# Two mixture-of-experts stages: the down-projection turned round, fed by split halves of the hidden tile, with weights streamed in per expert

## What was changed

In both stages the down-projection is turned round: the weights, now split into high and low f32r halves, are the stationary side, and the hidden tile, split too, streams 512 tokens in each of three products per chunk; the output has channels as rows. POOL copies the gelu tile to its high half, and VectorE subtracts to get the low half. Gates are stored to DRAM and read back as rows spread over the partitions; VectorE multiplies by them and sums the experts of a turn in SBUF, and TensorE turns the sum back once a turn. Weights no longer lie in SBUF: the first expert tiles come at the stage's start and the others during the first units, through two raw buffers, split by ScalarE (high) and POOL (low). Inputs are split a turn at a time, the units are unrolled, and the shared experts come first. Memory allocation is rearranged to make room (not shown).

```diff
-    for n in ("up_w", "down_w"):
-        w[n] = k.sb(n, [P, 8, 512], F32, k.layer1)
+        w[n] = k.sb("w_" + n, list(k.d[n].shape), k.d[n].dtype, k.layer1 if n == "L1_router" else k.attention1)
     for n in first:
         w[n] = k.sb("w_" + n, list(k.d[n].shape), k.d[n].dtype, k.layer0)
     for n in ("gate", "up", "down"):
@@ -152,7 +156,7 @@
         ones = k.sb("ones128", [P, P], ctx=local)
         spec = k.sb("fourier_ab", [P, 2, P], ctx=local)
         sa_b = k.sb("sa_bcast", [P, P], ctx=local)
-        k.later_loaded, k.big_loaded, raw_loaded = k.sem("later_loaded"), k.sem("ffn1_loaded"), k.sem("raw_loaded")
+        k.later_loaded, raw_loaded = k.sem("later_loaded"), k.sem("raw_loaded")
         summed, spectra, mixed = k.sem("setup_summed"), k.sem("setup_spectra"), k.sem("setup_mixed")
         prepared = k.sem("setup_prepared")
         with nc.Block() as block:
@@ -226,8 +230,6 @@
     sp.dma_start(w["lens_int"][:], k.d["lens"].partition_broadcast(P)).then_inc(k.later_loaded, 16)
     for n in k.later:
         sp.dma_start(w[n][:], k.d[n]).then_inc(k.later_loaded, 16)
-    for n in ("up_w", "down_w"):
-        sp.dma_start(w[n][:], k.d["L1_" + n]).then_inc(k.big_loaded, 16)
...
+    k.attention1.close()
...
+    UPS, DOWNS, XTS, GATES, BACK = (2, 3, 6, 0), (4, 5), (0, 7), 1, 7
+    NU, ND, NG = len(UPS), len(DOWNS), 3
     KINDS = 2 if bias else 1
+    ORDER = list(range(RE, E)) + list(range(RE))
+    UNITS = [(i, e) for i in range(TURNS) for e in ORDER]
+    ROUTED = [n for n, (i, e) in enumerate(UNITS) if e < RE]
+    EARLY, RAW = 2, 2
+    row_of_gates = nc.dram_tensor(f"{tag}_gate_rows", [GP, TURNS * N], F32).ap()
...
+        x_high, x_low = sb("x_high", [P, 2, N], F32R, c=KINDS), sb("x_low", [P, 2, N], F32R, c=KINDS)
+        raw = sb("raw", [P, 2, 512], c=RAW)
+        first_high, second_high, first_low, second_low = (sb(n, [P, E, 512], F32R) for n in ("first_high", "second_high", "first_low", "second_low"))
+        h, h_high, h_low = sb("h", [P, 4, N], c=2), sb("h_high", [P, 4, N], F32R, c=2), sb("h_low", [P, 4, N], F32R, c=2)
...
+        gate_row = sb("gate_row", [P, N], c=NG)
+        acc, scaled = [flat(above[:])[:, j * N:(j + 1) * N] for j in range(2)], flat(tie[:])[:, 0:N]
...
+            @block.sync
+            def _(sp):
+                def load(at):
+                    if at >= RAW:
+                        sp.wait_ge(w_low, 2 * (at - RAW) + 2)
+                    for j, source in enumerate((raw_first, raw_second)):
+                        sp.dma_start(raw[at % RAW][:, j, :], source[:, ORDER[at], :]).then_inc(raw_in[at % RAW], 16)
+
+                for at in range(RAW + EARLY + 1):
+                    load(at)
+                sp.wait_ge(gT_r, 1)
+                for j in range(TURNS):
+                    sp.dma_start(row_of_gates[:, j * N:(j + 1) * N], gateT[j * GP:(j + 1) * GP, :]).then_inc(stored, 16)
+                sp.wait_ge(stored, 16 * TURNS)
+                for n, (i, e) in enumerate(UNITS):
+                    if n >= 1 and n + RAW + EARLY < E:
+                        load(n + RAW + EARLY)
+                    if e >= RE:
+                        continue
+                    m = ROUTED.index(n)
+                    if m >= NG:
+                        sp.wait_ge(done, ROUTED[m - NG] + 1)
+                    sp.dma_start(gate_row[m % NG][:], row_of_gates[e, i * N:(i + 1) * N].partition_broadcast(P)).then_inc(rows_in[m % NG], 16)
+
+            def lows(pool, at):
+                e = ORDER[at]
+                for j, (high, low) in enumerate(((first_high, first_low), (second_high, second_low))):
+                    pool.wait_ge(w_high, 2 * at + j + 1)
+                    nc.gpsimd.tensor_tensor(low[:, e, :], raw[at % RAW][:, j, :], as_f32(high[:, e, :]), ALU.subtract).then_inc(w_low, 1)
...
-                with pool.Fori(0, E) as e:
-                    pool.wait_ge(w_high, e + 1)
-                    of = lambda x: flat(x[:, bass.ds(e, 1), :])
-                    nc.gpsimd.tensor_tensor(of(first_low), of(first), as_f32(of(first_high)), ALU.subtract).then_inc(w_low, 1)
+                for at in range(EARLY):
+                    lows(pool, at)
+                for n in range(len(UNITS)):
+                    for c in range(4):
+                        pool.wait_ge(act_r, 4 * n + c + 1)
+                        if n >= 2 and c == 0:
+                            pool.wait_ge(dn_ps, n - 1)
+                        nc.gpsimd.tensor_copy(h_high[n % 2][:, c, :], h[n % 2][:, c, :]).then_inc(high_r, 1)
+                    if n + EARLY < E:
+                        lows(pool, n + EARLY)
...
+            def split(v, order, j):
+                tt, ts = nc.vector.tensor_tensor, nc.vector.tensor_scalar
+                v.wait_ge(xT_r, j + 1)
+                if j >= 2:
+                    v.wait_ge(up_ps, 4 * E * (j - 1))
...
+            def low_halves(v, n):
+                for c in range(4):
+                    v.wait_ge(high_r, 4 * n + c + 1)
+                    nc.vector.tensor_tensor(h_low[n % 2][:, c, :], h[n % 2][:, c, :], as_f32(h_high[n % 2][:, c, :]), ALU.subtract).then_inc(low_r, 1)
+
+            def evict(v, order, n):
+                i, e = UNITS[n]
+                opening = e == ORDER[0]
+                out, mine = k.bank[DOWNS[n % ND]][:], acc[i % 2]
+                v.wait_ge(dn_ps, n + 1)
...
+                if e >= RE and opening:
+                    ins = nc.vector.tensor_scalar(mine, out, offset, None, ALU.add)
+                elif e >= RE:
+                    ins = nc.vector.scalar_tensor_tensor(mine, out, offset, mine, ALU.add, ALU.add)
+                else:
+                    m = ROUTED.index(n)
+                    v.wait_ge(rows_in[m % NG], 16 * (m // NG + 1))
+                    order.mark(nc.vector.scalar_tensor_tensor(mine if opening else scaled, out, offset, gate_row[m % NG][:], ALU.add, ALU.mult))
+                    order.settle()
+                    if not opening:
+                        order.mark(nc.vector.tensor_tensor(mine, mine, scaled, ALU.add))
...
+            def join(v, i):
+                v.wait_ge(back_ps, i + 1)
+                xs = k.x[:, i * T:(i + 1) * T, :]
+                nc.vector.tensor_tensor(xs, xs, k.bank[BACK][:].rearrange("p (t d) -> p t d", t=T), ALU.add).then_inc(joined, 1)
...
+                split(v, order, 0)
+                gates(v, order)
...
+                for n, (i, e) in enumerate(UNITS):
+                    low_halves(v, n)
+                    if n >= 1:
+                        evict(v, order, n - 1)
+                    if n % E == 1 and i >= 1:
+                        join(v, i - 1)
+                    if n % E == 2 and i + 1 < TURNS:
+                        split(v, order, i + 1)
+                evict(v, order, len(UNITS) - 1)
+                join(v, TURNS - 1)
...
-                act.wait_ge(loaded, 32)
-                with act.Fori(0, E) as e:
-                    nc.scalar.copy(flat(first_high[:, bass.ds(e, 1), :]), flat(first[:, bass.ds(e, 1), :])).then_inc(w_high, 1)
+                def highs(act, at):
+                    e = ORDER[at]
+                    act.wait_ge(raw_in[at % RAW], 32 * (at // RAW + 1))
+                    for j, high in enumerate((first_high, second_high)):
+                        nc.scalar.copy(high[:, e, :], raw[at % RAW][:, j, :]).then_inc(w_high, 1)
+
+                for at in range(RAW + EARLY):
+                    highs(act, at)
...
+                for n, (i, e) in enumerate(UNITS):
+                    if n == 1:
+                        act.wait_ge(gT_ps, 1)
+                        nc.scalar.copy(gateT[:], k.bank[GATES][:]).then_inc(gT_r, 1)
+                    for c in range(4):
+                        act.wait_ge(up_ps, 4 * n + c + 1)
+                        if n >= 2 and c == 0:
+                            act.wait_ge(dn_ps, n - 1)
+                        u = e * 4 + c
+                        nc.scalar.activation(h[n % 2][:, c, :], k.bank[UPS[(4 * n + c) % NU]][:], act_fn, bias=w["L3_b1"][:, u:u + 1] if bias else 0.0).then_inc(act_r, 1)
+                    if n + RAW + EARLY < E:
+                        highs(act, n + RAW + EARLY)
...
-            def down(pe, i, e):
-                pe.wait_ge(done, i * E + e + 1)
-                pe.wait_ge(act_r, i * E * 4 + e * 4 + 4)
-                gated = bias and e == E - 1
-                if gated:
-                    pe.wait_ge(gT_r, i + 2)
+            def up(pe, n):
+                i, e = UNITS[n]
+                kind = 0 if e >= RE else KINDS - 1
+                pe.wait_ge(halves, i + 1)
+                pe.wait_ge(w_low, 2 * ORDER.index(e) + 1)
+                for c in range(4):
+                    u = 4 * n + c
+                    if u >= NU:
+                        pe.wait_ge(act_r, u - NU + 1)
+                    hidden = k.bank[UPS[u % NU]][:]
+                    high, low = first_high[:, e, c * P:(c + 1) * P], first_low[:, e, c * P:(c + 1) * P]
```

(201 more changed lines are left out.)

20 lines of the change are left out of this document (4 added, 16 removed).

## The computation

```python
def _L1_ffn_ref(x, router_w, up_w, down_w):          # 8 experts, top 4, H = 512
    routing_weights = jax.nn.softmax(jnp.einsum('bsd,de->bse', x, router_w), axis=-1)
    topk_weights, topk_indices = jax.lax.top_k(routing_weights, K)
    topk_weights = topk_weights / jnp.sum(topk_weights, axis=-1, keepdims=True)
    h = jax.nn.gelu(jnp.einsum('bsd,edh->bseh', x, up_w))
    expert_outputs = jnp.einsum('bseh,ehd->bsed', h, down_w)
    ...
def _L3_ffn_ref(u, ...):                             # 8 routed experts (top 2) and 2 shared
    ...
    return u + h_s + h_r
```

## Baseline

| what | value |
|---|---|
| time, median of 3 (lowest to highest) | 1539.01 us (1537.61 to 1539.67) |
| profiled execution: its time, its span | 1541.98 us, 1540.1 us |
| busy share: PE, VectorE, ScalarE, POOL | 77%, 51%, 40%, 23% |
| units' matmuls, first stage (L1189 first, L1159 last) | 553 to 757 us of the span |
| units' matmuls, second stage | 1259 to 1533 us |
| granted clock from 1300 to 1500 us; PE busy there | 1.00; 200 of 200 us |
| one gelu activation of 128x512 (L1141) | 0.60 us first stage, 0.69 us second |
| a 256 KB transfer, issue to landing | 3.0 us |
| a 2048 KB transfer (up_w), issue to landing | 9.0 us |

### One profiled run, no edit

How to read it: one execution, slowest core, us unless ns; L and a number is a source line. 1 busy time by engine, 2 the same in 40 slices (tenths; PEclk the granted TensorE clock), 3 DMA queues, 4 the chain that set the end, 5 groups by cost and what they waited for, 6 DMA issues and landing times. The chain is left out here.

```text
span 1540.1 us, 24536 instructions
## 1 busy us (share of the span) xinstructions
PE 1191.7 (77%) x8066; PEld 911.8 (59%) x8066; DVE 790.1 (51%) x2640; ACT 611.4 (40%) x1407; POOL 351.8 (23%) x442
## 2 busy tenths in 40 slices
PE   4763469999999689999753867422888759999998
PEld 3542235666666579999741434321444348899997
DVE  3556625777777561111376864485777484111111
ACT  1325415555555334434222542102455543444442
POOL 1120004666667520000050005470000050000000
PEclk9885658999999979999876998665899959999999
DMA  4240000000000000000226200017111000000000
GB/s 134 66 182 0 27 0 1 1 1 1 1 1 2 1 1 1 0 0 0 98 95 203 88 24 0 1 43 213 52 50 49 2 1 1 1 0 0 0 0 27
DMA packets 48668, 52.77 MB, mean 34 GB/s; under 512 B 6532, under 2 KB 43415, under 8 KB 47200
## 3 DMA queue, kind: packets, MB, share of 16 engines
q1 hardware_dynamic: 48592, 51.83, 10.6%
HBM read 37.69 MB, written 14.91 MB: 34 GB/s over the span
## 5 line engine op out<-in xcount | busy, mean ns | idle before, releaser
L1113 DVE SCALAR_TENSOR_TENSOR x_stream<-bank,e_gate_now,x_stream 128x128 f32 x288 | 81.1, 345 | 357.9 <-PE bank L1159 338.5
L1141 ACT ACTIVATE e_h<-bank,w_L_b 128x512 f32<-128x512 f32 x160 | 106.4, 688 | 152.3 <-PE bank L1191 152.2
L1644 ACT ACTIVATE L_prob<-bank 128x512 f32<-128x512 f32 x192 | 112.6, 603 | 117.3 <-PE bank L1684 115.8
L1159 PE MATMUL bank<-w_L_W,e_h 128*128 128x128 f32 x1280 | 155.3, 280 | 4.8 <-DVE x_stream L1113 2.8
L1159 PEld LDWEIGHTS bank<-w_L_W,e_h 128*128 128x128 f32 x1280 | 152.1, 195 | 9.5 <-DVE x_stream L1113 3.2
L1613 DVE TENSOR_REDUCE L_nmax<-bank 128x2 f32<-128x512 f32 x192 | 123.1, 684 | 26.9 <-PE bank L1674 25.7
L1674 PE MATMUL bank<-L_ks,L_qs 128*128 128x256 bf16 x384 | 81.4, 299 | 53.7 <-DMA L_ks<-L_stack 44.2
L1141 ACT ACTIVATE e_h<-bank 128x512 f32<-128x512 f32 x128 | 76.4, 598 | 114.6 <-PE bank L1191 108.5
L1189 PE MATMUL bank<-e_x_high,e_first_high 128*128 x288 | 119.9, 416 | 1.0 <-DVEq L1090 1.0
L1159 PEld LDWEIGHTS bank<-down_w,e_h 128*128 128x128 f32 x1024 | 118.6, 192 | 2.2
L872 ACT ACTIVATE ca_prob<-ca_sm,ca_mx 128x128 f32<-128x128 f32 (+1 forms) x256 | 113.0, 447 | 16.1 <-DVE ca_mx L829 16.1
(11 more groups left out here) (338 smaller groups left out, 2179.2 us busy)
## 6 DMA issues: line engine op xcount, KB each, us to landing
L_stack<-L_parts SPq DMA_DIRECT2D x48, 256.0 KB, 3.0
w_L_W<-in_L_W SPq DMA_DIRECT2D x2, 2560.0 KB, 11.5
L_qs<-L_stack SPq DMA_DIRECT2D x8, 432.0 KB
L_ks<-L_stack SPq DMA_DIRECT2D x8, 432.0 KB
L_qs<-L_stack SPq DMA_DIRECT2D x8, 396.0 KB
L_ks<-L_stack SPq DMA_DIRECT2D x8, 396.0 KB
up_w<-in_L_up_w SPq DMA_DIRECT2D x1, 2048.0 KB, 9.0
down_w<-in_L_down_w SPq DMA_DIRECT2D x1, 2048.0 KB, 13.5
```

The lines of the kernel that those rows point to most:

```text
L1113: ins = nc.vector.scalar_tensor_tensor(xt, k.bank[DOWNS[e % ND]][:, t * P:(t + 1) * P], gate_now[:, t, e:e + 1], xt, ALU.mult, ALU.add)
L1141: nc.scalar.activation(h[e % 2][:, c, :], k.bank[UPS[u % NU]][:], act_fn, bias=w["L3_b1"][:, u:u + 1] if bias else 0.0).then_inc(act_r, 1)
L1159: ins = nc.tensor.matmul(o, h[e % 2][:, c, t * P:(t + 1) * P], second[:, e, c * P:(c + 1) * P], start=(c == 0), stop=(c == 3 and not gated))
L1644: nc.scalar.activation(flat(prob[h % NP][:]), k.bank[BE[h % 2]][:], ACT.Exp, scale=SCALE).then_inc(ex_r, 1)
```

## A guess before measuring

It took late units to be bound by POOL and VectorE partly taking turns, early ones by a streamed-weight chain: 47 us lost, 31 won, stage starts even, so 1539 + 16 = 1555 us, between 1518 and 1600; slower 0.63.

## Timing with the edit

Run time went up by 1.3%.

The changed kernel takes 1559.51 us in the median (1556.3 to 1560.51), the kernel before 1539.34 beside it: the ratio is 1.0128, 95% interval 1.011 to 1.0147. It is slower by about 20 us. The profiled executions span 1554.5 us against 1540.1.

The account below looks back on a forecast made before the run.

Parts of the forecast that it names:

- the ten early units: Four units in the first stage, six in the second, from the fifth expert on: 4.7 us lost each, 47 in all.
- the starts of the stages: Start of each stage, with later transposes and fewer splits: taken as even, no gain or loss.
- the late units: The 62 other units: 5.8 us each with POOL and VectorE partly taking turns, 0.5 saved each, 31 us won.
- a chain of the streamed weights through ScalarE, POOL and the queue: Early units: gelu, POOL's last copy, two subtractions, two transfers and two casts in sequence, about 11 us, 4.7 over today's.
- its two subtractions: POOL's two subtractions in the early units' chain: 2.46 us, from POOL's pace of 1.23 in the kernel before.
- POOL's last copy: Last copy of the gelu tile in the early units' chain: 0.65 us after the gelu.
- TensorE's pace itself: TensorE's own time for a unit after the change: 24 products at 0.235 us, 5.64 us.
- The hindrance: POOL and VectorE side by side in a unit seem to take turns; with some overlap the unit takes 5.8 us.
- The sum that was feared: A unit with POOL and VectorE fully in turn: four copies of 0.65 and five operations of 0.69, 6.05 us.
- The other side: Strongest faster case: no hindrance, 62 units save 0.66 each (41 us), chain 9 us (27 lost): 1525 us; faster had 0.30.

## Afterwards

### Why the prediction came out right, and where its terms were off

**The time.** Forecast was 1555 us, 16 above the kernel before; measured 1559.5, 20 above. The direction and the main cause were right. Three terms were off: the ten early units (four in the first stage, six in the second, while weights still stream in) lost 13 us more than forecast and the starts of the stages 8 more, and the late units won 20 more. That the sum came within 5 us is partly luck, as these errors cancel.

**The main cause: a chain of the streamed weights through ScalarE, POOL and the queue.** ScalarE, in order, does not begin the next unit's gelu before it has split a raw tile, whose load is issued only when POOL has made the low halves of the tile two before, behind its copies of the unit that ScalarE has just finished. The prediction put this chain at about 11 us for ten units and the loss at 47 us. The trace has 11.7 to 12.9 us for eight of them, and 13.4 and 14.8 for the first of each stage. Against the kernel before, the early units lost 27.7 + 32.4 = 60 us. That the chain turns the sign is shown by a run: with only the split on ScalarE moved one unit later, all work and transfers kept, the kernel took 1524.95 us, 1% less than the kernel before (ratio 0.9908, interval 0.9882 to 0.9934). The early units got 40 of the 60 us back.

The other 20 us were not the chain's alone. In that run the first pitch of each stage (the distance from the first unit's gelu to the second's) stayed at 13.7 and 14.9 us, where the kernel before has 3.1 and 2.4. There TensorE waits 6.9 and 9.9 us in the changed kernel for VectorE to make the gates, which it has to turn before the second unit's products. The prediction had no such wait in its sum. That the gates set these two pitches is read from the waits; no run moved them.

Where the chain was longer than forecast, it was POOL's part. The prediction had its two subtractions at 2.46 us, from the kernel before, where POOL's pace was 1.23; beside VectorE's subtractions they took about 3.4 (1.72 and 1.73 in the trace). And POOL's last copy ended 1.3 us behind the gelu, not 0.65.

**The late units: the step that failed.** The prediction took 5.8 us for a late unit, from POOL and VectorE partly taking turns, and 31 us won. Within a turn they took 5.44 us, TensorE's own pace (24 products at 0.227), and won 18.6 + 32.5 = 51 us. TensorE's pace itself had been put at 5.64, from 2.82 us for twelve products in the kernel before; there the first of the twelve, behind f32 products, takes 0.31 us to the next and the others 0.23, and in the changed kernel twelve take 2.72.

The hindrance was rightly seen: VectorE's subtraction took 0.96 us in the mean in the changed kernel, where POOL copies beside it, and 0.686 us (late units) in a run where ScalarE made the copies. The row that it was read from mixes two stretches, though: of the sixteen small VectorE operations in 11.97 us, the first eight, ahead of POOL's subtractions, start about 0.26 us apart, and only the other eight go one for one with them, at 1.22 us. The mistake was to book the hindrance as time, though VectorE still had room in a unit: with the copies on ScalarE the pitch within a turn stayed at 5.44. That run took 1507.15 us in all, but it also takes POOL's copies out of the chain. The unit at the first change of turn fell in it from 9.6 and 9.7 us to 5.91 and 6.05; how much of that is the hindrance stays open.

The sum that was feared, four copies of 0.61 and five operations of 0.69, is 5.9 us, more than the 5.44 that the units took. But recorded durations overlap: from start to start POOL's copies are 0.56 us apart at their closest and VectorE's subtractions 0.60, which makes 5.2. So full turns would fit into 5.44 us as well, and whether the two take them is not shown. How near the edge it was, another run shows: with four of the 24 products left out of each unit the kernel took 1559.72 us (one run), no less than with all 24, and within a turn the chain of a unit of 5.28 us ran through VectorE alone. TensorE gained within a turn and waited at its end.

The Trainium skill, "SBUF — State Buffer", section "Who interferes with whom", says that a VectorE instruction with two SBUF inputs contends with a GpSimd instruction that reads SBUF. The trace agrees in direction (0.69 us alone, up to 1.78 beside POOL).

**The start of a stage** was taken as even; it cost 4.1 us in each up to the first gelu, 8 in all. ScalarE has to split four raw tiles, two of which wait for POOL, before it copies the turned inputs that TensorE needs. With the copies moved ahead of the third and fourth tile TensorE's first product came 7.0 us earlier in the first stage, counted from the stage's start, and the kernel took 1548.64 us, 11 less.

**The other side**, 1525 us, was the prediction's strongest case for a faster kernel: POOL and VectorE not costing anything and a chain of 9 us. The first half came true in its effect, the second did not: the chain was longer, not shorter. That 1524.95 us appears with the split moved is a coincidence of sizes, as there the chain is cut and not shorter.

**In sum**, by the two spans: 60 lost in the early units, 8 at the starts, 51 won in the late units, some 3 won elsewhere: +14.4 us. The prediction had 47, 0 and 31. The turned down-projection was worth its 0.86 us in each late unit within a turn; the ten units at the stages' starts ate it.

### What to carry to other kernels

When resident data becomes a stream, follow one buffer round the ring through every in-order engine that touches it: if an engine that feeds the critical path also has to wait for the buffer, the whole ring becomes the pitch of that stretch, however idle each engine and however fast the transfer (2.9 us of a ring of 12). Issue the consumer's step a unit later than it could first run, so that the data is there when its turn comes. Two engines that slow each other cost time only where one of them is the slowest in the stretch: compare the stretched sum with the pace of the bottleneck, take the operations in it by their distance from start to start and not by their recorded durations, and look at the end of a turn, where a backlog is paid.

### What the runs showed of the hardware

- An f32r product of 512 columns costs 0.227 us from start to start at a granted clock of 1.00 in both kernels, and a unit's sixteen f32 products of 128x128 (32 records in the trace) cost 3.48 us: twelve of the former do the same down-projection in 2.72.
- POOL's copy of a 128x512 f32 tile to f32r took 0.61 us at the shortest and 1.61 at the longest. VectorE's subtraction of two SBUF tiles went from 0.68 to 1.78 us, and POOL's from 1.26 to 1.74, by what the other did: POOL's took 1.26 us beside VectorE's other operations at the start of a stage, and 1.71 to 1.74 beside its subtractions.
- In the early units of the first stage (566 to 610 us), where TensorE was busy for 28.3 of 44 us, the granted clock was 0.85 in the mean; it was 1.00 there in the kernel before, with TensorE busy throughout.
